# Both attentions of a macaron block rewritten: one head group prepared at a time, two heads in 64-row tiles of TensorE

## The diff under test

Columns of q and k are ordered by group of four heads (`by_group`), and rotation, normalisation, split and transposes are done for one group and one half of the tokens at a time: groups 0 and 1 ahead of the loop, groups 2 and 3 in steps of the loop. The layernorm's second pass in attn0 is folded into the weights and biases, and biases are added by a product with ones. The parts are two float32r tensors (`turned_hi`, `turned_lo`), transposed once per group; DMAs copy 16 rows each into `stacked`, where a head has 48 rows (50 with the shift) at row 0 or row 64. Two heads' score products thus stand in the upper and the lower 64 rows of TensorE, each with its own PSUM bank; both are reduced by one instruction. Three pairs of banks serve maxima and exponentials in turn. The maxima of the first half of a group's queries are shifted and used after 4 units instead of 12, so the loop has 58 steps. A unit on the diagonal still has its mask added by one product with the identity over all 128 rows for each head (`hide`).

```diff
-ARENA = 21 * 1024 + 416
-BATCH = 2
-PARTS = 6 * HD
-SHIFT = 3
+ARENA = 21632
+ROW = HD * 2 * GH
+PARTS = 3 * HD
+SHIFT = 2
+STRIPE = 64
+LAG = 2
 E = 16
...
+        exp_at, exp_step = {}, []
+        for unit in range(GROUPS * NU):
+            g, i = unit // NU, unit % NU
+            t = max(exp_step[-1] + 1 if unit else 0, g * NU + (FIRST if i < FIRST else NU) + LAG)
+            exp_at[t] = unit
+            exp_step.append(t)
+        STEPS = exp_step[-1] + 1
+
...
+        ring_of, ring_freed, last_in = {}, {}, {}
+        for t in range(STEPS):
+            for pair in range(2):
+                for job in ([("max", 2 * t + pair)] if t < GROUPS * NU else []) + ([("exp", 2 * exp_at[t] + pair)] if t in exp_at else []):
+                    r = len(ring_of) % 3 if t < GROUPS * NU else 1 + len(ring_of) % 2
+                    ring_freed[job] = last_in.get(r)
+                    ring_of[job] = r
+                    last_in[r] = job
+
...
+        def place(sp, s, g, n, cols):
+
+            sp.wait_ge(*s.after("stack_hi", 2 * g + n + 1))
+            sp.wait_ge(*s.after("stack_lo", 2 * g + n + 1))
+            for pair in range(2):
+                for slot in range(2):
+                    for side, parts in enumerate(((turned_hi, turned_hi, turned_lo), (turned_lo, turned_hi, turned_hi))):
+                        row = GH * HD * side + HD * (2 * pair + slot)
+                        for i, part in enumerate(parts):
+                            to = STRIPE * slot + HD * i
+                            sp.dma_start(stacked[g % 3][to:to + HD, side, pair, cols].bitcast(F32), part[row:row + HD, cols].bitcast(F32))\
+                              .then_inc(s[f"second_in{pair}" if n > g else f"stack_in{pair}"], 16)
+
+        def shift(sp, s, g, n):
+
+            sp.wait_ge(*s.after("neg_copied", 2 * g + n + 1))
+            for j in range(GH):
+                row = STRIPE * (j % 2) + PARTS
+                sp.dma_start(stacked[g % 3][row:row + SHIFT, 0, j // 2, n * HALF:(n + 1) * HALF].bitcast(F32),
+                             neg_rows[SHIFT * j:SHIFT * (j + 1), :].bitcast(F32)).then_inc(s["shift_in"], 16)
+
...
+        def sines(pool, s, kind, g, n):
+
+            pool.wait_ge(*s.after("table", NHALF if kind == "attn0" else 1))
+            pool.wait_ge(*s.after("taken", 4 * (n + 1)))
+            if g:
+                pool.wait_ge(*s.after("rotated", 2 * (g - 1) + n + 1))
+            first, second = twins(kind, of_group(qk_tok, g, n))
+            to_first, to_second = twins(kind, by_sin[n])
+            by_first, by_second = table_twins(kind, sine, n)
+            pool.tensor_tensor(to_first, second, by_first, ALU.mult)
+            pool.tensor_tensor(to_second, first, by_second, ALU.mult).then_inc(s["sines"], 1)
+
...
+        def cosines(dve, s, kind, g, n):
+
+            dve.wait_ge(*s.after("table", NHALF if kind == "attn0" else 1))
+            dve.wait_ge(*s.after("taken", 4 * (n + 1)))
+            dve.tensor_tensor(by_head(by_cos[n]), by_head(of_group(qk_tok, g, n)),
+                              bcast(cosine[:, 4 * n:4 * n + 4, :], 2, 2 * GH), ALU.mult).then_inc(s["cosines"], 1)
+
+        def rotate(dve, s, g, n):
+
+            dve.wait_ge(*s.after("cosines", 2 * g + n + 1))
+            dve.wait_ge(*s.after("sines", 2 * g + n + 1))
+            dve.tensor_tensor(of_group(qk_tok, g, n), by_cos[n], by_sin[n], ALU.add).then_inc(s["rotated"], 1)
+
...
+        def centre(dve, s, g, n):
+
+            dve.wait_ge(*s.after("summed", 2 * g + n + 1))
+            heads = by_head(of_group(qk_tok, g, n))
+            dve.scalar_tensor_tensor(heads, bcast(head_stat[n][:].rearrange("p (b h) -> p b h", b=4), 3, HD), -1.0 / HD, heads,
+                                     ALU.mult, ALU.add).then_inc(s["centred"], 1)
...
+        def gain_first(dve, s, n):
+
+            dve.wait_ge(*s.after("scaled", n + 1))
+            link(dve, "dve", dve.tensor_tensor(q_heads(0, n), q_heads(0, n), wide(gain), ALU.mult))
+            dve.tensor_tensor(q_heads(0, n), q_heads(0, n), wide(offset), ALU.add).then_inc(s["tok"], 1)
+
+        def stack_dve(dve, s, g, n):
+
+            dve.wait_ge(*s.after("stack_hi", 2 * g + n + 1))
+            q = slice(n * HALF, (n + 1) * HALF)
+            dve.tensor_tensor(turned_lo[:, q], stack_bank(g, n)[:], turned_hi[:, q].bitcast(F32), ALU.subtract).then_inc(s["stack_lo"], 1)
...
+        def negate(dve, s, g, n):
+
+            hs = slice(GH * g, GH * (g + 1))
+            dve.wait_ge(*s.after("maxed", 2 * (g * NU + (FIRST if n == 0 else NU))))
+            if g or n:
+                dve.wait_ge(*s.after("neg_turned", 2 * g + n))
+            largest = row_max[:, 0:4, hs, 0]
+            if n:
+                link(dve, "dve", dve.tensor_tensor(group_max[:], row_max[:, 4:TB, hs, 0], row_max[:, 4:TB, hs, 1], ALU.max))
+                largest = group_max[:]
+            link(dve, "dve", dve.tensor_scalar(neg_max[:, :, :, 0], largest, -1.0, None, ALU.mult))
+            dve.scalar_tensor_tensor(neg_max[:, :, :, 1], largest, -1.0, neg_max[:, :, :, 0].bitcast(F32), ALU.mult, ALU.subtract)\
+               .then_inc(s["negated"], 1)
 
...
+                    b, c, k0, w = MAX_UNITS[u]
+                    for pair in range(2):
+                        job = 2 * t + pair
+                        dve.wait_ge(*s.after("scores", job + 1))
+                        dve.reduce_max(row_max[:, b, GH * g + 2 * pair:GH * g + 2 * pair + 2, c], rings[ring_of["max", job]][:, :, 0:w],
+                                       axis=AX_X).then_inc(s["maxed"], 1)
...
+                    ahead = g + 2
+                    if ahead < GROUPS:
+                        if u == 3:
+                            for n in range(NHALF):
+                                cosines(dve, s, kind, ahead, n)
+                        if u == 4:
+                            for n in range(NHALF):
+                                rotate(dve, s, ahead, n)
...
+            def strip(slot, n):
+                return slice(STRIPE * slot, STRIPE * slot + n)
+
+            def hide(dsts, mask):
+
+                for dst in dsts:
+                    ins = pe.matmul(dst, ident_b[:], mask[:], start=False, stop=True)
+                return ins
+
+            def max_scores(t, pair):
+                g, u = t // NU, t % NU
                 b, c, k0, w = MAX_UNITS[u]
+                job = 2 * t + pair
                 if u == 0:
-                    pe.wait_ge(*s.after("stack_copied", 8 * (g + 1)))
-                for j in heads_of:
-                    job = m * GH + j
-                    bank, ahead = max_bank(job)
-                    if job >= ahead:
-                        pe.wait_ge(*s.after("maxed", job - ahead + 1))
-                    diagonal = k0 + w == (b + 1) * P
-                    ins = pe.matmul(banks[bank][:, 0:w], stacked[g % 3][0:PARTS, 0, j, b * P:(b + 1) * P],
-                                    stacked[g % 3][0:PARTS, 1, j, k0:k0 + w], start=True, stop=not diagonal)
-                    if diagonal:
-                        ins = pe.matmul(banks[bank][:, w - P:w], ident_b[:], mask_qk[:], start=False, stop=True)
-                    ins.then_inc(s["scores"], 1)
+                    pe.wait_ge(*s.after(f"stack_in{pair}", landed(g)))
+                if g == 0 and u == FIRST:
+                    pe.wait_ge(*s.after(f"second_in{pair}", landed(0)))
+                if t == 0:
+                    pe.wait_ge(*s.after("v_taken", TB // 2))
+                    pe.wait_ge(*s.after("stack_lo", NHALF))
+                ring_wait("max", job)
+                two = rings[ring_of["max", job]]
+                diagonal = k0 + w == (b + 1) * P
+                for slot in range(2):
+                    ins = pe.matmul(two[:, slot, 0:w], stacked[g % 3][strip(slot, PARTS), 0, pair, b * P:(b + 1) * P],
+                                    stacked[g % 3][strip(slot, PARTS), 1, pair, k0:k0 + w], start=True, stop=not diagonal)
+                if diagonal:
+                    ins = hide([two[:, slot, w - P:w] for slot in range(2)], mask_qk)
+                ins.then_inc(s["scores"], 1)
+
+            def ring_wait(kind_of_job, job):
+
+                before = ring_freed[kind_of_job, job]
+                if before:
+                    pe.wait_ge(*s.after({"max": "maxed", "exp": "exped"}[before[0]], before[1] + 1))
 
             def exp_scores(unit, pair):
-                g = unit // NU
-                n, k, q0, w = EXP_UNITS[unit % NU]
-                if unit >= 1:
-                    pe.wait_ge(*s.after("exped", 2 * unit + pair - 1))
+                g, i = unit // NU, unit % NU
+                n, k, q0, w = EXP_UNITS[i]
+                job = 2 * unit + pair
+                if pair == 0 and i in (0, FIRST):
+                    pe.wait_ge(*s.after("shift_in", 16 * GH * (2 * g + n + 1)))
+                    if i == 0:
+                        pe.wait_ge(*s.after("ones_in", 32 * min(3, max(2, g + 1))))
```

(159 more changed lines are left out.)

826 lines of the change are left out of this document (377 added, 449 removed).

## The program it belongs to

```python
x = x + 0.5 * ffn(layernorm(x))            # 256 -> 1024 -> 256, with a Walsh-Hadamard transform
x = x + attn0(layernorm(x))
x = x + 0.5 * ffn(layernorm(x))
x = x + 0.5 * moe(layernorm(x))            # 16 experts, top 4
x = x + attn1(layernorm(x))
x = x + 0.5 * moe(layernorm(x))

def attn0(x):
    q = (layernorm(x) * qn_g + qn_b) @ Wq + bq
    k, v = (layernorm(x) * kvn_g + kvn_b) @ Wkv + bkv
    q, k = (layernorm(rotary(t * hd ** -0.25, norm(x))) * ln_g + ln_b for t in (q, k))   # per head
    w = softmax(causal(q @ k.T / sqrt(hd)))
    return (w @ v) @ Wo + bo

def attn1(x):
    q, k, v = x @ w_qkv.T + b_qkv
    w = softmax(causal(rope(q) @ rope(k).T / sqrt(hd)))
    return w @ v
```

## Where the time went without the edit

| what | value |
|---|---|
| median of 3 runs | 1313.19 us (1312.94 to 1317.55) |
| span of the profiled execution | 1314.6 us |
| TensorE (PE) busy | 1112.0 us, 85% |
| VectorE (DVE) busy | 879.6 us, 67% |
| ScalarE (ACT) busy | 529.9 us, 40% |
| GpSimd (POOL) busy | 440.2 us, 33% |

### One profiled run, no edit

How to read it: one execution, slowest core, us unless ns; L and a number is a source line. 1 busy time by engine, 2 the same in 40 slices (tenths; PEclk the granted TensorE clock), 3 DMA queues, 4 the chain that set the end, 5 groups by cost and what they waited for, 6 DMA issues and landing times. The chain is left out here.

```text
span 1314.6 us, 17328 instructions
## 1 busy us (share of the span) xinstructions
PE 1112.0 (85%) x6088; PEld 779.4 (59%) x6088; DVE 879.6 (67%) x1585; ACT 529.9 (40%) x818; POOL 440.2 (33%) x434
## 2 busy tenths in 40 slices
PE   4995327998899979999999955799888899999997
PEld 3784224443357848777777844344433587777775
DVE  5466789677443447777777769966743577777775
ACT  3333125665643333333333321566565333333332
POOL 2024343330000105555554434432001355555452
PEclk9998658999899989999999977898989799999999
DMA  3100000000010012112222200000000221122210
GB/s 137 51 1 1 0 1 1 2 1 1 1 37 13 0 59 71 70 65 76 80 80 80 54 0 0 1 1 18 32 1 0 98 64 67 70 80 80 80 56 32
DMA packets 19867, 51.38 MB, mean 39 GB/s; under 512 B 6320, under 2 KB 10304, under 8 KB 19808
## 3 DMA queue, kind: packets, MB, share of 16 engines
q1 hardware_dynamic: 18784, 50.29, 11.4%
q10 hardware_dynamic: 1024, 0.30, 0.1%
HBM read 49.41 MB, written 1.18 MB: 38 GB/s over the span
## 5 line engine op out<-in xcount | busy, mean ns | idle before, releaser
L815 POOL TENSOR_TENSOR arena<-arena 128x512 f32<-128x512 f32 x128 | 165.3, 1292 | 305.5 <-DVE arena L799 262.1
L756 DVE TENSOR_TENSOR hid_lo<-arena,hid_hi 128x512 fp32r<-128x512 f32 x128 | 148.4, 1159 | 144.1 <-ACT hid_hi L772 143.0
L1200 DVE TENSOR_REDUCE row_max<-all_banks 128x1 f32<-128x512 f32 (+3 forms) x384 | 191.2, 550 | 73.2 <-PE all_banks L1351 46.0
L772 ACT ACTIVATE hid_hi<-arena 128x512 fp32r<-128x512 f32 x128 | 81.2, 634 | 311.0 <-POOL arena L815 308.7
L392 PE MATMUL all_banks<-xt_hi,wr_hi 128*128 128x512 f32 x512 | 201.3, 393 | 2.0 <-DVE xt_lo L327 2.0
L392 PE MATMUL all_banks<-xt_lo,wr_hi 128*128 128x512 f32 x512 | 200.3, 391 | 0.0
L392 PE MATMUL all_banks<-xt_hi,wr_lo 128*128 128x512 f32 x512 | 200.2, 391 | 0.0
L1039 ACT ACTIVATE arena<-all_banks 128x1024 f32<-128x1024 f32 (+1 forms) x192 | 153.6, 813 | 100.3 <-PE all_banks L1366 77.7
L392 PE MATMUL all_banks<-hid_hi,wr_hi 128*128 128x512 f32 x256 | 103.4, 404 | 20.2 <-DVE hid_lo L756 20.2
L392 PEld LDWEIGHTS all_banks<-xt_hi,wr_hi 128*128 128x128 f32 x512 | 96.9, 189 | 25.5 <-issue 3.0
L392 PEld LDWEIGHTS all_banks<-xt_lo,wr_hi 128*128 128x128 f32 x512 | 97.0, 189 | 20.2
(11 more groups left out here) (207 smaller groups left out, 1938.7 us busy)
## 6 DMA issues: line engine op xcount, KB each, us to landing
arena<-in_moe_w SPq DMA_DIRECT2D x32, 770.0 KB, 5.7
arena<-score_rows SPq DMA_DIRECT2D x32, 512.0 KB, 4.2
arena<-in_attn_wqkv SPq DMA_DIRECT2D x2, 768.0 KB, 5.1
x<-in_x SPq DMA_DIRECT2D x1, 1024.0 KB, 6.2
arena<-in_w1t SPq DMA_DIRECT2D x1, 1024.0 KB, 8.7
arena<-in_w3t SPq DMA_DIRECT2D x1, 1024.0 KB, 11.2
arena<-in_w2t SPq DMA_DIRECT2D x1, 1024.0 KB, 14.4
out<-x SPq DMA_DIRECT2D x1, 1024.0 KB, 4.5
```

The source lines that it names most:

```text
L756: dve.tensor_tensor(hid[u % 2][1][:], m_scaled[u % 2], hid[u % 2][0][:].bitcast(F32), ALU.subtract)\
L772: act.activation(hid[u % 2][0][:], m_scaled[u % 2], ACT.Copy).then_inc(s["hid_hi"], 1)
L815: pool.tensor_tensor(m_scaled[u % 2], m_hid[u % 2], score_wide[par][:, n * HALF:(n + 1) * HALF], ALU.mult)\
L1200: dve.reduce_max(row_max[:, b, GH * g + j, c:c + 1], banks[max_bank(job)[0]][:, 0:w], axis=AX_X)\
```

## On the chip

Slower: a run takes 3.9% more time than it did.

The change made the kernel slower: 1366.40 us (median of 6; 1356.14 to 1370.63) against 1313.15 us, a ratio of 1.0392 with a 95% interval of 1.0353 to 1.0431. The profiled execution of after has a span of 1360.0 us, that of before 1314.6 us: 45.4 us more.

What follows compares the result with a forecast made beforehand. VectorE was taken to set the pace before each first score, TensorE to be busy for most of the loops. Savings of 44 + 52 - 10 = 86 us gave 1225 us, range 1165 to 1280.

Steps and rivals of the forecast that it cites:

- The preparation before the first score: Before each attention's first score: preparing only the first group shortens 59 to about 37, 51 to about 29: minus 44 us.
- Two heads side by side: Score loops: two heads' products run together, up to 0.6 us of TensorE's 3.1 us per step; 0.35 us counted off 48 steps.
- The masks: Diagonal jobs in the loops: changing to a full-height mask product and back, 233 ns each, could eat most of the gain.
- One reduction for two heads: Score loops: two heads share one maximum, saving about 0.15 us per reduction, 0.3 us per step from VectorE.
- the three steps fewer: Score loops: 58 steps, not 61; with 0.35 us off 48 steps, about 26 us per loop, 52 us in all.
- the 10 us given back for the rotations: Score loops: rotations of the other groups move in, where VectorE has room; 10 us taken off the gain.
- The other side: Shape changes and row copies stall TensorE, clock falls towards 0.6, each loop grows by 25 us: about 1320 us; slower 0.08.

## Afterwards

### Why the prediction was wrong

- **Outcome.** Forecast was 1225 us (1165 to 1280), faster with a chance of 0.88; measured were 1366.40 us against 1313.15 us, slower by 3.9%. The main cause is in the loops over the scores: TensorE stops for 0.10 us at every change between 64-row score tiles and the 128-row mask product, it waits at the start of each loop for 48 row copies issued one by one, and its granted clock falls from 0.92 to 0.69 and 0.75. With the masks added in the heads' own 64-row tiles and half of the first copies issued by a second queue the kernel took 1316.5 us: these two make up 50 of the 53 us lost. The masks are the larger: mended alone they gave back 30 us, the copies alone 16 us. That the forecast gain did not come even then goes with the clock, 0.76 in those loops against 0.92 before; its share was not measured by itself.
- **The preparation before the first score.** Forecast: minus 44 us, 22 us in each attention, since only the first group of heads is prepared. Right in kind, and more in sum: 91 to 46 us and 56 to 42 us, 59 us; but the single terms were 45 and 14 us, twice what was said and two thirds of it. In attn1 TensorE was not mostly idle there, as the forecast had it, but busy for 29.9 of 51 us. And the end of this stretch is not where the loop gets going. The operands now reach their rows by copies, 48 of them at 0.63 us each on one queue, and TensorE was busy for only 6.8 of the next 24 us and 9.1 of 27 us. The sum had no term for this; the copies stood only in the sentence on the other side. With half of them on ScalarE's queue 16 us went, 20 us where the masks had been mended too.
- **Two heads side by side.** Forecast: up to 0.6 us per step from TensorE, of which 0.35 us were counted with the rest. The mechanism is real: two heads over 512 columns take 0.34 us from start to start at full clock, against 0.43 us one after the other. The step that failed is this term, 0.35 us off each of 48 steps, 17 us a loop, and it failed twice. At full clock already, score products and masks of a loop take an estimated 94 us in the change against 80 us before, because of the masks (next point); with the masks in 64-row tiles they take 67 us, 13 us less than before. And the sum took for granted that a step with less streaming runs at the same clock. The loops ran at a mean granted clock of 0.69 and 0.75, not 0.92, and in 42 us of the first loop TensorE counted as busy for 41.8 us at 0.50, that is 1.2 GHz. With every score product made twice, 61 us more streaming at 2.4 GHz, 42 us at the same place had a clock of 1.00 and the whole kernel took 1372.3 us, only 6 us more; in the kernel with the masks in 64-row tiles and the first copies on two queues, 1321.0 us in place of 1316.5 us, the loops at 0.87 and 0.92 in place of 0.76. About 20 us of the 61 went into waits of TensorE, the rest was made up by the faster clock. So the lower clock stands against what the pairs save in columns; how much of it that takes was not measured.
- **The masks.** Forecast: a change of tile shape may cost the fill of the pipeline and eat most of the gain, taken from 233 ns for a product of 128 columns. Right in mechanism, and the size is 0.10 us a change: with only the masks of the kernel before put in 64-row tiles (half of each mask left out), around its 96-row score products, that kernel took 1413.6 us, 100 us more for 512 masks. That is 1024 changes, 102 us by the price at full clock; but the clock of its loops fell too, from 0.92 to 0.89 and 0.76, so the run does not part the stops from the clock. In the change a job of 256 columns with its masks takes 0.53 us at full clock, and 0.32 us with the masks in 64-row tiles. Over 256 such jobs that is 54 us at full clock; putting the masks in 64-row tiles gave 30 us in the change, and 33 us where half of the first copies were on a second queue.
- **One reduction for two heads.** Forecast: 0.15 us saved for each pair. 955 ns in place of twice 550 ns, as said. Nothing shows that it bought time: VectorE was busy for only 123 of 232 us in the loop of attn0, which speaks against its setting the pace, but no run left this part out. The same holds for the three steps fewer and for the 10 us given back for the rotations: no run parts them from the rest.
- **The other side.** The sentence on a slower end named the changes of shape, the row copies and a clock falling towards 0.6, with 25 us a loop and 1320 us. All three came, with 63 and 39 us a loop, more than the shorter preparation gave back; the forecast had given this side a chance of 0.08.

What stays open: how long these loops would take at the full clock without added work; no run had that. Nor was it tried to leave out all of the copies' wait. That more score products bring TensorE's clock back up was shown; what in the rewritten loops pulls it down was not varied in any other way and stays open. The Trainium skill's page TensorE: Matmul & The Clock Gate, Part 1, says that the clock has two levels, that the throttled one is the default and that activity releases it. The trace agrees on the two levels, 0.50 and 1.00, and on the direction; but a TensorE that the profile counted as busy for 41.8 of 42 us stayed at the lower one.

### What to carry to other kernels

Count the changes of tile shape on TensorE, at 0.10 us each by the starts of neighbouring products, before packing small products into half-height tiles; everything accumulated between them should have the same shape. Here a saving in streamed columns on TensorE brought nothing while its clock fell, so read the granted clock of the stretch beside busy time, and test it by making the products twice: if that is nearly free, columns were not the price, and busy time tells how much of the added work only filled waits. Many small copies on one queue are a chain of their own, here 0.63 us a copy.

### What the runs showed of the hardware

- The change with every score product made twice was 6 us slower than without, and TensorE's clock over the whole execution rose from 0.865 to 0.910. The two loop stretches stayed at 428 us, although TensorE had been busy for 377 of them and got 61 us of streaming more.
- A change between 64-row and 128-row tiles costs 0.10 us at full clock in either direction: in the kernel before, a head's score product and its mask took 0.12, 0.17, 0.23 and 0.28 us over 128 to 512 columns (medians), and 0.32, 0.37, 0.42 and 0.48 us with the mask in 64 rows. The profile counts that time as busy: TensorE busy 217.4 of 229 us in the first loop of the kernel before with 64-row masks, against 169.0 of 193 us without.
- One copy of 16 rows takes 0.63 us to issue on SyncE's queue and lands 2.0 us (32 KB) or 2.3 to 2.4 us (64 KB) after its issue, in the median.
